# A new order of steps, new banks and other counts of dummy transposes in an eight-core kernel of four graph layers

### Which function is being tuned?

```python
h = jnp.maximum(_layernorm(x, axis=-1), 0.0)
x = x + _L0_gnn_ref(h, adj, L0_gnn_W)          # relu([h, adj @ h / deg] @ W.T)
h = jnp.maximum(_layernorm(x, axis=-1), 0.0)
x = x + _L1_gnn_ref(h, adj, L1_gnn_W_qk, L1_gnn_W_v)   # softmax over nodes of sum(q k' * adj), times v
h = jnp.maximum(_layernorm(x, axis=-1), 0.0)
x = x + _L2_gnn_ref(h, adj, ...)               # three layers adj @ (h @ W) + b, relu after two
h = jnp.maximum(_layernorm(x, axis=-1), 0.0)
x = x + _L3_gnn_ref(h, adj, ...)               # attention, then three hops of diffusion, relu
```

### What was edited?

The four lists are written in another order: the same steps, each once, on the same engines, with other neighbours. The bank of each TensorE step is dealt anew. The dummy transposes ahead of sage_y/0 go from 5 to 3, those ahead of turn0/1 from 12 to 18, those ahead of turn_first/1 stay 5. Loads, stores and the steps themselves are unchanged. The head of each list:

```diff
 WARM_UP = 20
-FILL = {("turn_first", 1): 5, ("sage_y", 0): 5, ("turn0", 1): 12}
+FILL = {("turn_first", 1): 5, ("sage_y", 0): 3, ("turn0", 1): 18}
 DMA_INC = 16
...
 TENSOR = """
-    turn_first/0.0 turn_first/1.1 sage_y/0.2 turn0/1.3 sage0/0.4 sage1/0.5 turn0/2.6 sage_y/1.7 sage_y/2.0 sage1/1.1
-    turn0/3.2 sage0/1.3 sage1/2.4 sage0/2.5 turn1/0.6 sage_y/3.7 turn0/4.0 qkv1/0.1 qkv0/0.2 sage1/3.3 turn0/5.4
-    adj_k/0.5 sage0/3.6 turn1/1.7 logit_row/0.0 sage_y/4.1 sage_y/5.2 qkv1/1.3 sage0/4.4 qkv0/1.5 sage1/4.6 adj_k/1.7
-    turn1/2.0 sage1/5.1 turn0/6.2 prob_col/0.3 logit_row/1.4 turn1/3.5 qkv0/2.6 qkv1/2.7 sage_y/6.0 adj_k/2.1
-    sage0/5.2 qkv1/3.3 turn0/7.4 prob_col/1.5 logit_row/2.6 qkv0/3.7 turn1/4.0 near1/0.1 sage0/6.2 sage1/6.3 adj_k/3.4
-    prob_col/2.5 sage_y/7.6 hid1/0.7 qkv1/4.0 qkv0/4.1 near1/1.2 att_w/0.3 logit_row/3.4 sage0/7.5 near2/0.6 sage1/7.7
-    adj_k/4.0 turn1/5.1 hid1/1.2 hid2/0.3 prob_col/3.4 logit_row/4.5 qkv0/5.6 near1/2.7 near2/1.0 qkv1/5.1 supp3/0.2
...
+    turn_first/0.1 turn_first/1.6 sage_y/0.3 turn0/1.0 sage0/0.1 sage1/0.6 turn0/2.2 sage_y/1.7 sage_y/2.4 sage1/1.0
+    sage0/1.1 turn0/3.2 sage0/2.3 turn1/0.1 sage1/2.4 sage_y/3.5 qkv1/0.1 qkv0/0.0 turn1/1.3 turn0/4.7 sage0/3.6
+    sage1/3.5 adj_k/0.3 qkv0/1.4 turn0/5.3 logit_row/0.0 qkv1/1.5 sage_y/4.1 sage_y/5.2 adj_k/1.6 turn1/2.7 sage0/4.5
+    logit_row/1.1 sage1/4.6 prob_col/0.0 turn0/6.4 sage0/5.7 qkv1/2.2 qkv0/2.6 turn0/7.1 prob_col/1.2 turn1/3.5
+    adj_k/2.6 sage_y/6.0 logit_row/2.3 sage_y/7.2 qkv0/3.5 sage1/5.4 turn1/4.0 near1/0.1 sage0/6.6 sage1/6.7 qkv1/3.3
+    hid1/0.5 prob_col/2.1 adj_k/3.3 qkv0/4.2 near1/1.4 logit_row/3.6 qkv1/4.1 att_w/0.5 near2/0.0 sage0/7.6 hid1/1.3
+    sage1/7.5 prob_col/3.2 turn1/5.0 adj_k/4.7 hid2/0.4 qkv1/5.2 qkv0/5.5 near1/2.1 turn1/6.4 logit_row/4.0 near2/1.7
...
 SCALAR = """
-    turn_first/0 split_first/0 split_first/1 adj_hi/0 turn_first/1 split/1 sage_y/0 scale0/1 adj_hi/1 split/2 turn0/1
-    scale0/2 adj_hi/2 sage0/0 turn0/2 sage1/0 sage_y/1 scale0/3 sage_y/2 turn0/3 split/3 adj_hi/3 sage1/1 sage0/1
-    scale0/4 turn1/0 split/4 sage0/2 sage_y/3 sage1/2 turn0/4 qkv1/0 scale0/5 qkv0/0 turn0/5 sage1/3 sage0/3 split/5
-    turn1/1 adj_hi/4 sage_y/4 adj_hi/5 sage_y/5 qkv1/1 softmax/0 sage0/4 qkv0/1 split/6 scale0/6 turn1/2 adj_hi/6
-    sage1/4 turn0/6 turn1/3 adj_hi/7 sage1/5 qkv0/2 qkv1/2 scale0/7 softmax/1 sage_y/6 scale2/0 sage0/5 softmax/2
...
+    split_first/0 split_first/1 turn_first/0 turn_first/1 adj_hi/0 split/1 sage_y/0 scale0/1 adj_hi/1 turn0/1 scale0/2
+    adj_hi/2 sage0/0 sage1/0 turn0/2 sage_y/1 scale0/3 split/2 sage_y/2 sage1/1 sage0/1 turn0/3 adj_hi/3 turn1/0
+    sage0/2 sage_y/3 scale0/4 sage1/2 qkv0/0 turn1/1 qkv1/0 turn0/4 sage0/3 adj_hi/4 split/3 scale0/5 sage1/3 qkv0/1
+    turn0/5 split/4 split/5 qkv1/1 softmax/0 sage_y/4 sage_y/5 turn1/2 adj_hi/5 scale0/6 sage1/4 softmax/1 turn0/6
+    sage0/4 scale0/7 qkv1/2 qkv0/2 turn0/7 turn1/3 sage_y/6 adj_hi/6 sage0/5 scale2/0 softmax/2 sage_y/7 qkv0/3
...
 VECTOR = """
-    first_stats/0 degree/0 first_stats/1 degree_inv/0 first_scale/0 first_scale/1 turn_first/0 split_first/0
-    split_first/1 degree/1 turn_first/1 stats0/1 moments0/1 degree_inv/1 split/1 stats0/2 moments0/2 degree/2 sage_y/0
-    degree_inv/2 turn0/1 degree/3 stats0/3 moments0/3 degree_inv/3 turn0/2 stats0/4 degree/4 sage_y/1 moments0/4
-    stats1/0 moments1/0 sage_y/2 degree_inv/4 stats0/5 scale1/0 moments0/5 turn0/3 degree/5 split/2 turn1/0
-    degree_inv/5 stats0/6 stats1/1 moments0/6 moments1/1 sage_y/3 turn0/4 degree/6 scale1/1 adj_k/0 turn0/5 stats1/2
...
+    degree/0 first_stats/0 degree_inv/0 first_stats/1 first_scale/0 first_scale/1 split_first/0 turn_first/0
+    split_first/1 turn_first/1 stats0/1 moments0/1 degree/1 split/1 degree_inv/1 stats0/2 moments0/2 degree/2 sage_y/0
+    degree_inv/2 stats0/3 turn0/1 degree/3 moments0/3 turn0/2 degree_inv/3 stats0/4 sage_y/1 stats1/0 moments1/0
+    split/2 sage_y/2 scale1/0 degree/4 turn0/3 stats1/1 moments0/4 turn1/0 degree/5 degree_inv/4 moments1/1 stats0/5
+    moments0/5 scale1/1 degree_inv/5 sage_y/3 stats0/6 turn1/1 stats0/7 stats1/2 moments1/2 adj_k/0 turn0/4 moments0/6
...
 GPSIMD = """
-    rstd_first/0 rstd_first/1 rstd0/1 adj_lo/0 rstd0/2 adj_lo/1 rstd0/3 x1/0 adj_lo/2 rstd1/0 rstd0/4 x1/1 rstd0/5
-    adj_lo/3 x1/2 rstd1/1 x1/3 rstd0/6 adj_lo/4 rstd1/2 adj_lo/5 rstd1/3 rstd0/7 x1/4 rstd1/4 rstd2/0 adj_lo/6 x1/5
-    x2_bias/0 rstd2/1 adj_lo/7 rstd1/5 x1/6 rstd2/2 x1/7 rstd1/6 rstd1/7 rstd2/3 rstd2/4 rstd3/0 x2_bias/1 x3_bias/0
...
+    rstd_first/0 rstd_first/1 adj_lo/0 rstd0/1 rstd0/2 adj_lo/1 rstd0/3 x1/0 adj_lo/2 rstd1/0 x1/1 adj_lo/3 rstd0/4
+    rstd1/1 rstd0/5 x1/2 rstd1/2 x1/3 adj_lo/4 rstd0/6 rstd0/7 adj_lo/5 rstd1/3 x1/4 rstd1/4 rstd2/0 adj_lo/6
+    x2_bias/0 rstd2/1 adj_lo/7 x1/5 x2_bias/1 x1/6 rstd1/5 rstd2/2 rstd1/6 x2_bias/2 x1/7 rstd2/3 x2_bias/3 rstd1/7
...
```

More of the change, by code:

```diff
@@ L39 @@
-    prob_col/2.5 sage_y/7.6 hid1/0.7 qkv1/4.0 qkv0/4.1 near1/1.2 att_w/0.3 logit_row/3.4 sage0/7.5 near2/0.6 sage1/7.7
-    adj_k/4.0 turn1/5.1 hid1/1.2 hid2/0.3 prob_col/3.4 logit_row/4.5 qkv0/5.6 near1/2.7 near2/1.0 qkv1/5.1 supp3/0.2
-    adj_k/5.3 turn1/6.4 hid2/1.5 prob_col/4.6 logit_row/5.7 hid1/2.0 gcn0/0.1 gcn1/0.2 qkv0/6.3 qkv1/6.4 near2/2.5
-    turn1/7.6 prob_col/5.7 near1/3.0 adj_k/6.1 supp3/1.2 hid1/3.3 logit_row/6.4 hid2/2.5 qkv0/7.6 qkv1/7.7 near1/4.0
-    gcn0/1.1 gcn1/1.2 supp3/2.3 adj_k/7.4 near2/3.5 prob_col/6.6 logit_row/7.7 turn3/0.0 hid1/4.1 hid2/3.2 near1/5.3
@@ new lines @@
+    sage1/7.5 prob_col/3.2 turn1/5.0 adj_k/4.7 hid2/0.4 qkv1/5.2 qkv0/5.5 near1/2.1 turn1/6.4 logit_row/4.0 near2/1.7
+    supp3/0.6 adj_k/5.3 hid2/1.5 hid1/2.0 gcn0/0.6 prob_col/4.4 logit_row/5.1 qkv0/6.7 qkv1/6.3 turn1/7.1 gcn1/0.0
+    near2/2.2 prob_col/5.0 supp3/1.4 near1/3.6 adj_k/6.7 hid2/2.2 gcn1/1.0 gcn0/1.1 qkv0/7.3 logit_row/6.6 hid1/3.7
+    near1/4.5 prob_col/6.1 turn3/0.4 qkv1/7.0 supp3/2.1 near2/3.3 hid1/4.6 adj_k/7.7 diff_y0/0.5 turn3/1.2 diff_y1/0.7
+    gcn1/2.4 logit_row/7.0 near1/5.6 hid2/3.1 prob_col/7.3 att_rows/0.5 near2/4.0 gcn0/2.6 hid1/5.4 hid2/4.0
@@ new lines @@
+    diff_y0/1.3 supp3/3.1 diff_y1/1.5 near1/6.2 near2/5.7 gcn0/3.1 supp3/4.4 turn3/2.0 trans/0.5 att_rows/1.2 gcn1/3.6
+    hid2/5.1 hid1/6.6 diff_y1/2.0 near1/7.7 diff_y0/2.4 gcn1/4.6 diff_z/0.3 trans/1.6 gcn0/4.5 supp3/5.7 near2/6.5
+    att_rows/2.3 diffuse1/0.1 hid1/7.2 turn3/3.4 diffuse0/0.3 gcn1/5.0 diff_z/1.6 gcn0/5.2 hid2/6.5 diff_y1/3.2
+    diff_y0/3.1 near2/7.7 att_rows/3.0 trans/2.4 supp3/6.3 diff_z/2.5 gcn0/6.3 hid2/7.7 gcn1/6.3 diffuse0/1.4
+    turn3/4.2 diffuse1/1.3 diffuse1/2.6 turn3/5.5 diffuse0/2.0 supp3/7.1 diff_y0/4.7 diff_y1/4.3 diff_y0/5.0
@@ L54 @@
+    att_rows/4.2 diff_y1/5.4 trans/3.3 diff_z/3.5 gcn1/7.6 gcn0/7.7 att_rows/5.3 turn3/6.2 trans/4.6 diffuse0/3.1
+    diffuse1/3.5 diff_z/4.7 trans/5.5 diff_y0/6.1 diff_y1/6.0 diffuse0/4.4 att_rows/6.6 diffuse1/4.3 turn3/7.5
+    diff_z/5.7 diff_y0/7.2 diff_y1/7.5 trans/6.4 diffuse1/5.0 att_rows/7.1 diff_z/6.3 diffuse0/5.7 trans/7.1
+    diff_z/7.2 diffuse1/6.0 diffuse0/6.3 diffuse0/7.4 diffuse1/7.5
 """.split()
 SCALAR = """
-    turn_first/0 split_first/0 split_first/1 adj_hi/0 turn_first/1 split/1 sage_y/0 scale0/1 adj_hi/1 split/2 turn0/1
@@ L57 @@
-    scale0/2 adj_hi/2 sage0/0 turn0/2 sage1/0 sage_y/1 scale0/3 sage_y/2 turn0/3 split/3 adj_hi/3 sage1/1 sage0/1
-    scale0/4 turn1/0 split/4 sage0/2 sage_y/3 sage1/2 turn0/4 qkv1/0 scale0/5 qkv0/0 turn0/5 sage1/3 sage0/3 split/5
-    turn1/1 adj_hi/4 sage_y/4 adj_hi/5 sage_y/5 qkv1/1 softmax/0 sage0/4 qkv0/1 split/6 scale0/6 turn1/2 adj_hi/6
-    sage1/4 turn0/6 turn1/3 adj_hi/7 sage1/5 qkv0/2 qkv1/2 scale0/7 softmax/1 sage_y/6 scale2/0 sage0/5 softmax/2
-    turn0/7 turn1/4 qkv1/3 near1/0 qkv0/3 split/7 scale2/1 sage1/6 sage_y/7 sage0/6 hid1/0 split_att/0 near1/1 qkv0/4
@@ L62 @@
[L62 to L71, removed]
@@ L72 @@
-    diff_y0/6 att_rows/6 diff_y1/6 exponent/6 diff_z/5 transition/6 diff_y0/7 att_rows/7 exponent/7 trans/6 diff_y1/7
-    transition/7 trans/7 diff_z/6 diff_z/7
+    split_first/0 split_first/1 turn_first/0 turn_first/1 adj_hi/0 split/1 sage_y/0 scale0/1 adj_hi/1 turn0/1 scale0/2
+    adj_hi/2 sage0/0 sage1/0 turn0/2 sage_y/1 scale0/3 split/2 sage_y/2 sage1/1 sage0/1 turn0/3 adj_hi/3 turn1/0
+    sage0/2 sage_y/3 scale0/4 sage1/2 qkv0/0 turn1/1 qkv1/0 turn0/4 sage0/3 adj_hi/4 split/3 scale0/5 sage1/3 qkv0/1
@@ new lines @@
+    turn0/5 split/4 split/5 qkv1/1 softmax/0 sage_y/4 sage_y/5 turn1/2 adj_hi/5 scale0/6 sage1/4 softmax/1 turn0/6
+    sage0/4 scale0/7 qkv1/2 qkv0/2 turn0/7 turn1/3 sage_y/6 adj_hi/6 sage0/5 scale2/0 softmax/2 sage_y/7 qkv0/3
+    near1/0 adj_hi/7 sage1/5 turn1/4 sage1/6 scale2/1 qkv1/3 sage0/6 near1/1 qkv0/4 softmax/3 hid1/0 split_att/0
+    near2/0 split/6 sage0/7 split/7 qkv1/4 scale2/2 turn1/5 sage1/7 hid2/0 hid2_hi/0 hid1/1 near1/2 qkv0/5 qkv1/5
```

(57 more changed lines are left out.)

### What did one profiled run look like?

One profiled execution on the slowest core, in us unless ns is written; L12 is line 12 of the kernel. 1 busy time (PEld: TensorE's weight loads), 2 busy tenths in 40 slices (PEclk: granted clock), 3 DMA queues, 4 the chain that ended last, 5 costly groups with the idle time before them and its releaser, 6 DMA issues.

```text
span 184.1 us, 4286 instructions; the slowest of 8 cores (183.0 to 184.1 us)
## 1 busy us (share of the span) xinstructions
PE 175.5 (95%) x1412; PEld 173.3 (94%) x1412; DVE 142.0 (77%) x474; ACT 119.2 (65%) x284; POOL 89.8 (49%) x165
## 2 busy tenths in 40 slices
PE   6678999999999999999999999999999999999993
PEld 6568999999999999999999999999999999999992
DVE  2595699899999979897979899758636677748463
ACT  3248779679767385676486889669754565566620
POOL 2255679578279344220387093956200320996052
PEclk9997999999999999999999999999999999999998
DMA  6999993000000000000000000000100000014013
GB/s 149 252 249 336 353 211 113 0 4 0 0 4 0 5 0 0 2 0 4 0 0 5 0 4 0 0 4 0 59 4 0 2 5 0 0 61 171 0 59 116
DMA packets 5493, 9.98 MB, mean 54 GB/s; under 512 B 736, under 2 KB 2272, under 8 KB 5472
## 3 DMA queue, kind: packets, MB, share of 16 engines
q1 hardware_dynamic: 5184, 9.31, 16.4%
q10 hardware_dynamic: 288, 0.39, 0.8%
HBM read 7.61 MB, written 2.10 MB: 53 GB/s over the span
## 4 chain that ended last, share of the span: by engine, by line
PE 91%; DVE 3%; DMA 3%; POOL 1%; ACT 1%; issue 0%; SPq 0%; POOLq 0%; DVEq 0%
PE bank L924 24%; PE bank L926 24%; PE bank L925 24%; PE bank L1064 8%; PE bank L938 6%; DMA given<-in_packed_dram 3%; PE bank L1076 2%; PE bank L1120 1%; PE bank L1098 1%; ACT z_s L515 1%; PE bank L1089 1%; PE bank L1083 0%; PE bank L1109 0%; DVE hT_lo_s L704 0%; POOL rstd L380 0%
## 5 line engine op out<-in xcount | busy, mean ns | idle before, releaser
L374 POOL TENSOR_SCALAR var_eps<-mean_var 128x2 f32<-128x2 f32 x31 | 9.2, 296 | 59.5 <-DVE mean_var L679 58.5
L924 PE MATMUL bank<-w_hop_lo,hT_hi_s 128*128 128x256 f32 (+1 forms) x96 | 28.3, 295 | 0.0
L926 PE MATMUL bank<-w_hop_hi,hT_hi_s 128*128 128x256 f32 (+1 forms) x96 | 27.0, 281 | 0.0
L925 PE MATMUL bank<-w_hop_hi,hT_lo_s 128*128 128x256 f32 (+1 forms) x96 | 27.0, 281 | 0.0
L380 POOL TENSOR_TENSOR rstd<-var_eps,minus_half 128x2 f32<-128x2 f32 x31 | 22.8, 734 | 0.7
L671 DVE BATCH_NORM_STATS2 stats<-given 128x6 f32<-128x256 f32 x62 | 22.8, 410 | 0.1
L515 ACT ACTIVATE z_s<-given,shift,rstd 128x256 f32<-128x256 f32 x32 | 17.4, 594 | 6.4 <-POOL shift L394 6.4
L925 PEld LDWEIGHTS bank<-w_hop_hi,hT_lo_s 128*128 128x128 f32 x96 | 18.2, 190 | 0.0
L924 PEld LDWEIGHTS bank<-w_hop_lo,hT_hi_s 128*128 128x128 f32 x96 | 18.2, 189 | 0.0
L926 PEld LDWEIGHTS bank<-w_hop_hi,hT_hi_s 128*128 128x128 f32 x96 | 18.1, 189 | 0.0
L938 PE MATMUL bank<-ident,z_s 128*128 128x128 f32 x92 | 14.3, 279 | 1.9 <-ACT z_s L515 1.9
(11 more groups left out here) (166 smaller groups left out, 661.4 us busy)
## 6 DMA issues: line engine op xcount, KB each, us to landing
given<-in_packed_dram SPq DMA_DIRECT2D x4, 512.0 KB, 11.0
out_dram<-given SPq DMA_DIRECT2D x7, 256.0 KB, 2.1
given<-in_packed_dram SPq DMA_DIRECT2D x3, 384.0 KB, 8.3
...
```

What stands on the lines that cost most here:

```text
L924: nc.tensor.matmul(out_ap, lh, rl, start=start, stop=False, skip_group_check=True)
L925: nc.tensor.matmul(out_ap, ll, rh, start=False, stop=False, skip_group_check=True)
L926: return nc.tensor.matmul(out_ap, lh, rh, start=False, stop=stop, skip_group_check=True)
```

### How long did it take before?

| what | before |
|---|---|
| time, median of 3 runs | 186.17 us (185.85 to 186.92) |
| span of the profiled execution, slowest core | 184.1 us (core 4) |
| spans of the 8 cores | 183.0 to 184.1 us |
| cores with a mean granted clock of 1.000 | 0, 3, 6: 183.1, 183.2, 183.0 us |
| core 4 | 184.1 us, clock 0.988 |
| TensorE busy (matmuls), core 4 | 175.5 us, 95% |
| VectorE, ScalarE, GpSimd busy | 142.0, 119.2, 89.8 us |
| waits of TensorE in the records, core 4 | 1.9 us for ScalarE's z (turn0/1), 1.8 us for VectorE's z (first transposes), 1.6 us for the identity |

### What was predicted before the run?

TensorE was taken to bound the body, busy 20.00 of 20.00 us between 40 and 60 us. With 1.0 us off, all from the start, 186.17 - 1.0 = 185.2 us, range 183.8 to 187.0.

### Faster or slower?

Run time went up by 1.3%.

The kernel after took 188.91 us (median of 4 runs, 188.64 to 189.11), against 186.17 us for the kernel before in the same comparison. The ratio is 1.0133 with a 95% interval of 1.0085 to 1.018: the change makes the kernel slower by about 2.5 us.

What follows compares the result with a forecast made beforehand.

Steps and rivals of the forecast that it cites:

- the start gains 1.0 us: Kernel start: slowest core would gain 1.5 us, but full-clock cores soon hold the end, so 1.0 us off.
- the clock stays up behind turn0/1: Start, about 15.75 to 18.5 us: eighteen dummy transposes shrink the gap to 1.2 us; most cores avoid a 1.2 us clock loss.
- VectorE's earlier statistics start turn0/1 0.3 us sooner: Start: VectorE takes pair 1's statistics ahead of degree/1 (0.33 us in the chain), so turn0/1 starts 0.3 us sooner.
- nothing changes in the body: Behind the start: TensorE is busy throughout and no product is removed, so the new order changes nothing there.
- the way to the other side: Between 40 and 60 us: late VectorE low halves cost TensorE 2.2 us, ending at 187.4 us; slower given 0.21.

### Why was the prediction wrong: the body, not the start?

The forecast was 185.2 us, 1.0 us faster; measured were 188.91 us, 2.5 us slower. Below, the start of the kernel ends with the last product of sage_y/2, TensorE's ninth step, the body ends with TensorE's last product, and the tail is the rest; lengths of gaps are by the distance of the starts of two products. "Before" and "after" are the two kernels. Its steps, one by one:

- **That the start gains 1.0 us held, as far as it can be seen.** On the slowest core the start took 21.0 us instead of 22.0 us. In a variant with the old body and the new start (the new dummy counts, and the new order of the other three engines up to there), though, the slowest core gained only 0.1 us, so how this gain divides between counts and order stays open.
- **That the clock stays up behind turn0/1 (TensorE's transposes of pair 1) with 18 dummy transposes was right on most cores.** TensorE's gap before turn0/1 shrank from 1.93 to 1.32 us in the median of the eight cores, where 1.2 us was forecast. From turn0/1 to the last product of sage_y/2 a core needs 6.0 to 6.5 us, or 7.4 to 7.7 us where the clock fell on the way, so the fall costs some 1.4 us (1.2 us in the forecast). In before the clock fell there on 5 of 8 cores, in after on none, and in all nine traces of kernels with 18 dummies on 4 of 72 cores. What the forecast didn't foresee: on 3 of the 8 cores of after the clock fell earlier, between 8 and 12 us, behind a gap of 2.1 to 2.2 us before the very first transposes.
- **That VectorE's earlier statistics start turn0/1 0.3 us sooner was about right.** From the first dummies behind the first transposes to turn0/1, the cores needed 6.85 us before and 6.4 us after in the median, some 0.4 us less. That the statistics alone did this is not shown, since the orders of ScalarE and GpSimd and the dummy counts changed too.
- **That nothing changes in the body is the step that failed.** The body, from the end of sage_y/2 to the last product, went from 158.42 to 162.31 us. No product was added: TensorE had four gaps of 1.77, 0.38, 1.15 and 0.62 us that were not there before. The forecast read a TensorE that was busy all through behind its first 15 us and put the change of the body at nothing, without a row on how long before its use each of VectorE's results was ready. A VectorE that hands over late was named as the way to the other side, with a loss of 2.2 us at ten or so places between 40 and 60 us, where VectorE was busiest. The loss was 3.9 us and came as four gaps, at 26, 31, 61 and 76 us, and only the one at 61 us was near that stretch: the busy share did not point at them. The tail lost another 0.2 us, whose cause stays open.

**The main cause** is the new order on VectorE and GpSimd: VectorE is held up by GpSimd's adds x1/j (the running x of pair j behind the first layer, 128x512 values) just ahead of results that TensorE needs soon. In one place VectorE waits for an add while steps that are ready stand behind the waiting one; in the other an add runs beside a step of VectorE and stretches it. At 58.4 us VectorE stood still for 1.19 us before the statistics of pair 5 while the softmax's quotient, with its input there, waited behind them (moved ahead of them, it ran at 58 us), and TensorE lost 1.15 us. At 23.8 us the add x1/1 had just started on GpSimd when VectorE came to z1/0 (the normalised input of the second layer, pair 0), which took 2.09 instead of 0.72 us, the first half beside x1/1 and the second beside GpSimd's next step, and TensorE lost 1.77 us. The kernel after with GpSimd's x1/1 and adjacency 3 exchanged, VectorE's stats1/1 and stats1/5 moved behind the ready steps, and the banks of turn1/6 and supp3/0 exchanged, TensorE's order otherwise untouched, had a body of 159.24 us: 3.07 of the 3.9 us were back, of which 0.6 us belong to the exchange of banks and 2.5 us to the orders of VectorE and GpSimd, and the kernel took 186.16 us instead of 188.91 us. Its ratio to before was 1.0027 (1.0001 to 1.0053), so the better start did not make up for the rest of the body and the tail.

The rivals fell for this part of the loss. Moving TensorE's early steps of pair 1 back instead, with one step of VectorE and one of ScalarE, left the body at 162.25 us: the gap of 1.77 us became 0.75 us and five smaller gaps made up the rest. On top of the mended orders of VectorE and GpSimd, the body was the same with either place of those steps (159.31 and 159.24 us). A VectorE that is too slow as a whole is excluded too, since its steps stayed the same while 2.5 us came back.

The single causes do not share out cleanly. With GpSimd's exchange alone z1/0 was short again (0.73 us), but the body gained only 0.28 us, since VectorE then stood 0.94 us at stats1/1, the statistics of x1/1. Moving the quotient alone gained 0.53 us of 1.15 us, since turn1/4, a low half that TensorE needs next, was still behind stats1/5. The exchange of banks gained the 0.6 us of its gap, as the difference of 1.41 us for all three changes and 0.28 and 0.53 us for the other two: turn1/6 had shared a bank with a result that VectorE read late. What makes the last 0.8 us, which stand before turn1/0 and turn1/1, stays open.
